# Macaron transformer block: three late token ranges, first q/k rows picked by matmuls, outputs transposed, eight banks in one pool

**Trace summary.** One profiled execution on the slowest core, in us unless ns is written; L12 is line 12 of the kernel. 1 busy time (PEld: TensorE's weight loads), 2 busy tenths in 40 slices (PEclk: granted clock), 3 DMA queues, 4 the chain that ended last, 5 costly groups with the idle time before them and its releaser, 6 DMA issues. The chain is left out here.

```text
span 246.2 us, 4434 instructions; the slowest of 8 cores (242.5 to 246.2 us)
## 1 busy us (share of the span) xinstructions
PE 230.7 (94%) x1599; PEld 130.0 (53%) x1607; DVE 159.6 (65%) x353; ACT 133.2 (54%) x258; POOL 56.5 (23%) x88
## 2 busy tenths in 40 slices
PE   7859999997999999999999999999998999998994
PEld 2447898784545323333533523233353458896893
DVE  4697735428839756599899899999433215755242
ACT  2545622630126533475568769868689963802360
POOL 4634454471022010100100100100110002750281
PEclk9999999999579655799999999999999999999999
DMA  6971000143014400001000000000001100002002
GB/s 141 253 230 35 4 0 0 31 139 122 0 37 115 126 14 1 6 20 24 3 23 18 8 0 4 1 3 0 0 14 28 31 0 23 4 0 85 0 3 91
DMA packets 10071, 10.07 MB, mean 41 GB/s; under 512 B 2512, under 2 KB 9104, under 8 KB 10048
## 3 DMA queue, kind: packets, MB, share of 16 engines
q1 hardware_dynamic: 10048, 9.76, 14.7%
HBM read 5.83 MB, written 2.82 MB: 35 GB/s over the span
## 5 line engine op out<-in xcount | busy, mean ns | idle before, releaser
L813 ACT ACTIVATE probs<-banks 128x512 f32<-128x512 f32 (+1 forms) x160 | 78.5, 593 | 32.4 <-PE banks L1113 28.8
L939 DVE TENSOR_REDUCE maxima<-banks 128x1 f32<-128x512 f32 (+3 forms) x128 | 66.5, 583 | 15.4 <-PE banks L1113 13.1
L708 POOL TENSOR_TENSOR h_lo<-h_sb,h_hi 128x512 fp32r<-128x512 f32 x24 | 30.5, 1289 | 51.9 <-ACT h_hi L780 51.6
L1149 PE MATMUL o_ps<-probs,v_aug 128*32 128x512 f32 (+3 forms) x384 | 41.2, 520 | 0.2
L978 PE MATMUL banks<-x_hi,w_hi 128*128 128x512 f32 x96 | 38.1, 404 | 3.2 <-DVE x_lo L894 3.2
L1100 PE MATMUL banks<-k_rows,q_rows 27*128 27x512 bf16 (+3 forms) x192 | 37.3, 358 | 2.6 <-DMA k_rows<-k_rows_dram 1.7
L978 PE MATMUL banks<-x_lo,w_hi 128*128 128x512 f32 x96 | 36.9, 393 | 0.3 <-issue 0.3
L1100 PE MATMUL banks<-q_rows,k_rows 30*128 30x512 bf16 (+3 forms) x192 | 33.2, 343 | 1.0 <-DVE x_lo L894 0.7
L911 DVE TENSOR_TENSOR h_sb<-act_sb,banks 128x512 f32<-128x512 f32 x24 | 16.3, 685 | 22.0 <-PE banks L978 15.0
L939 DVE TENSOR_REDUCE maxima_own<-banks 128x1 f32<-128x384 f32 (+2 forms) x64 | 26.5, 481 | 2.0 <-PE banks L1113 1.9
L780 ACT CAST h_hi<-h_sb 128x512 fp32r<-128x512 f32 x24 | 14.7, 619 | 19.9 <-DVE h_sb L911 19.7
(11 more groups left out here) (85 smaller groups left out, 221.6 us busy)
## 6 DMA issues: line engine op xcount, KB each, us to landing
o_c<-o_t SPq DMA_DIRECT2D x32, 32.0 KB
out<-x SPq DMA_DIRECT2D x4, 256.0 KB, 2.3
q_rows_dram<-qk_parts SPq DMA_DIRECT2D x6, 144.0 KB, 2.3
k_rows_dram<-qk_parts SPq DMA_DIRECT2D x6, 144.0 KB, 2.5
q_rows<-q_rows_dram SPq DMA_DIRECT2D x8, 108.0 KB
k_rows<-k_rows_dram SPq DMA_DIRECT2D x8, 108.0 KB
w_f<-w_gate SPq DMA_DIRECT2D x3, 256.0 KB, 5.6
w_f<-w_up SPq DMA_DIRECT2D x3, 256.0 KB, 6.4
```

Of the source, the lines that this page charges most:

```text
L708: nc.gpsimd.tensor_tensor(h_lo[:, m, :], h_sb[:, m % 3, :], h_hi[:, m, :], ALU.subtract).then_inc(hlo_done, 1)
L813: nc.scalar.activation(probs[:, unit % PROBS, j, 0:n], bank(("S", a, u, j))[:, 0:n], ACT.Exp).then_inc(exp_done, 1)
L939: last = nc.vector.tensor_reduce(to, bank(("MX", a, u, j))[:, o:o + n], AX_X, ALU.max)
L1149: last = nc.tensor.matmul(o_ps[ROWS * j:ROWS * (j + 1), f:f + n], v_aug[:, t, g * HPG + j, :], probs[:, (E0[a] + u) % PROBS, j, o:o + n], ...
```

**Old kernel.**

| what | value |
|---|---|
| time, median of 3 runs | 246.15 us (245.87 to 246.51) |
| profiled execution: its own time | 248.39 us |
| profiled execution: span of the slowest core | 246.2 us (all cores 242.5 to 246.2) |
| mean granted TensorE clock of that core | 0.936 (all cores 0.934 to 0.948) |
| TensorE matmuls busy | 230.7 us (94%) |
| VectorE busy | 159.6 us (65%) |
| ScalarE busy | 133.2 us (54%) |
| GpSimd busy | 56.5 us (23%) |

**Task.**

```python
def ffn(x, w_gate, w_up, w_down):        # hidden 768, integer weights / 127
    h = silu(x @ wg.T) * (x @ wu.T)
    return h @ wd.T

def attn(x, wq, wk, wv, wo, head_dirs, scale):   # 16 heads; q, k: 3 dims, v: 16 dims
    q3, k3, v = split(x @ wq), split(x @ wk), split(x @ wv)
    q_on_dir = einsum('bhtd,hd->bht', q3, head_dirs)
    k_on_dir = einsum('bhtd,hd->bht', k3, head_dirs)
    scores = einsum('bhtd,bhsd->bhts', q3, k3) * scale + q_on_dir[..., :, None] * k_on_dir[..., None, :]
    scores = where(causal, scores, -inf)
    return merge_heads(softmax(scores) @ v) @ wo

x = x + 0.5 * ffn(layernorm(x))
x = x + attn(layernorm(x))
x = x + 0.5 * ffn(layernorm(x))          # x: (8, 1024, 256) float32
```

**Patch.** The second chunk is cut in two ranges of 256 tokens from attention on, so there are three late ranges (512, 256, 256 tokens), each with its own attention groups, output projection, layernorm and feed-forward; the q/k and v products stay by chunk. Score pieces are packed into banks by `packed()`. For the first chunk, the DRAM store and reload of the q/k rows is replaced: 24 matmuls with 0/1 selection matrices put the parts at their rows, and VectorE and ScalarE copy them out; the row layout of a head is now three times ten rows (nine part products and one row of the maximum), 30 rows for both kinds of scores. The attention output is transposed on TensorE (OT), normalized on VectorE with the reciprocal of its sums, and transposed back (TO), in place of DMAs and spreading matmuls; the output projection adds up in two steps. All eight PSUM banks are one pool and PV takes a bank of it for each group. The low parts of the last feed-forward are made by VectorE instead of GpSimd, the second feed-forward of the three late ones uses the tanh form as the first does, six warming matmuls are added, and the scheduler has new ranks (BUSY from 56 to 69) and a second rule for fillers (LOW). The core of the diff:

```diff
-BANKS = 7
+BANKS = 8
 PREFIX = 3
-BY_TANH = (False, False, True, False)
+BY_TANH = (False, False, True, True, False)
 PIECES = 3
-BLOCKS = 8
-RS_ROWS = 64
-WARMING = (22, 6)
+WARMING = (22, 12)
...
+LATE = ((0, 4), (4, 6), (6, 8))
+NR = len(LATE)
+CHUNK_OF = tuple(lo // TPC for lo, _ in LATE)
+TILES = ((0, 4), (4, 8), (0, 4), (4, 8), *LATE)
+NLN, NQ = len(TILES), 2 + NR
...
+def packed(strips):
+
+    units = []
+    for strip in strips:
+        for unit in units:
+            if sum(s[2] for s in unit) + strip[2] <= CHUNK and unit[0][3] == strip[3]:
+                unit.append(strip)
+                break
+        else:
+            units.append([strip])
+    out = []
+    for unit in units:
+        o, pieces, masks = 0, [], []
+        for t, f, n, masked, at in unit:
+            pieces.append((t, f, n, o))
+            masks += [o // P + at] if masked else []
+            o += n
+        out.append((tuple(pieces), tuple(masks)))
+    return out
...
+    for r, (lo, hi) in enumerate(LATE):
+        f = CHUNK_OF[r] * TPC
+        strips = [(k, span(r).start, (hi - lo) * P, False, 0) for k in range(lo)]
+        strips += [(k, (k - f) * P, (hi - k) * P, True, 0) for k in range(lo, hi)]
+        units.append(packed(strips))
...
+                if (engine == "tensor" and ("BR",) in ready_at and order[engine][-1][0] != "FI" and pick_banks(1)
+                        and recent() < RANK["LOW"] * self.WINDOW / 100):
+                    fill(engine)
+                    continue
...
+            if q < NQ - 1:
+                add("gpsimd", ("HL", q, m), 119 + 2.27 * cols, 1, after=[("HH", q, m)])
+            else:
+                add("vector", ("HL", q, m), 76 + 1.04 * cols, 1, after=[("HH", q, m)])
...
+        if c == 0:
+            for g in range(NG):
+                for of_k in range(2):
+                    add("tensor", ("RR", g, of_k), 680 if of_k else 1, RANK["RR"] - of_k, after=[("Q3", c), ("PK",)], banks=1)
+                    add("scalar" if of_k else "vector", ("RW", g, of_k), 480 if of_k else 610, 0.5,
+                        after=[("RR", g, 1)], frees=[(("RR", g, of_k), None)])
...
+        add("tensor", ("OT", a), 120 * tiles, RANK["OT"], after=[("O", a)], banks=1)
+        add("vector", ("RC", a), 90 + 26 * tiles, 0.5, after=[("OT", a)])
+        add("vector", ("ON", a), 65 + 0.52 * cols, 0.5,
+            after=[("RC", a)] + [("TO", b, k) for b in old for k in range(KC)], frees=[(("OT", a), None)])
         if g % 2:
             k = g // 2
-            add("vector", ("RC", c, k), 480, 1, after=[("OM", b, j) for b in (a - 1, a) for j in range(HPG)])
-            add("tensor", ("RB", c, k), 900, 1, after=[("RC", c, k), ("SP",)], banks=1)
-            add("vector", ("ON", c, k), 610, 0.5, after=[("RB", c, k)], frees=[(("RB", c, k), None)])
-    for c in range(NCH):
-        for h in range(2):
-            add("tensor", ("WO", c, h), 1720, RANK["WO"][c], after=[("ON", c, k) for k in range(KC)], banks=1)
-            add("vector", ("WR", c, h), 600, 1, after=[("WO", c, h)], frees=[(("WO", c, h), None)])
+            add("tensor", ("TO", r, k), 120 * tiles, RANK["TO"], after=[("ON", a)], banks=1)
+            add("scalar", ("TC", r, k), 64 + 0.84 * cols, 1,
+                after=[("TO", r, k)] + [("WO", b, HALVES[2 + b] - 1, KC - 1) for b in old], frees=[(("TO", r, k), None)])
+            for h in range(HALVES[2 + r]):
+                add("tensor", ("WO", r, h, k), 870, RANK["WO"][r], after=[("TC", r, k)], banks=0 if k else 1)
...
-        o_ps = ctx.enter_context(nc.psum_tensor("o_ps", [P, CHUNK], F32))
-
-        q_dram = nc.dram_tensor("q_rows_dram", [NCH, PARTS, PARTS, HD3 * H, CHUNK], BF16).ap()
-        k_dram = nc.dram_tensor("k_rows_dram", [NCH, PARTS, PARTS, HD3 * H, CHUNK], BF16).ap()
+
+        rows_dram = nc.dram_tensor("rows_dram", [2 * HEAD_ROWS, SLOTS, CHUNK], BF16)
...
                 elif kind == "LD":
 
-                    c, j, of_k = k
+                    c, g, of_k = k
                     sp.wait_ge(rows_saved[c][of_k], SAVED)
-                    sp.wait_ge(rows_filled, 2)
-                    rows = (k_dram if of_k else q_dram)[c].rearrange("n m (j d g) t -> j (n m) d (g t)", j=HPG, d=HD3)
-                    to = (k_rows if of_k else q_rows)[ROWS * j:ROWS * j + ROW_MAX, c, :, :]
-                    sp.dma_start(to.rearrange("r g t -> r (g t)"), rows[j]).then_inc(rows_loaded[c][j], 16)
-                elif kind == "OM":
-
-                    a, j = k
-                    c, g = divmod(a, NG)
-                    sp.wait_ge(o_copied, a + 1)
-                    if c:
-                        sp.wait_ge(wo_ready, c * 2)
-                    r = (g % KC * HPG + j) * HD
-                    sp.dma_start(o_c[r:r + HD, g // KC, :],
-                                 o_t[a % 2][ROWS * j:ROWS * j + HD, :]).then_inc(o_moved[c][g], 16)
-                    r = g % KC * HPG + j
-                    sp.dma_start(sums[r:RS_ROWS:RS_ROWS // BLOCKS, c * KC + g // KC, :],
-                                 o_t[a % 2][ROWS * j + HD:ROWS * j + HD + 1, :].rearrange(
-                                     "p (b n) -> p b n", b=BLOCKS)).then_inc(o_moved[c][g], 16)
+                    sp.wait_ge(rows_filled, 16 * 3)
+                    head = HD3 * SLOTS
+                    rows = rows_at(of_k, g * HPG * head, [[head, HPG], [1, ROWS]])
+                    sp.dma_start((k_rows if of_k else q_rows)[:, c, g, :], rows).then_inc(rows_loaded[c][g], 16)
...
+                elif kind == "PK":
+
+                    nc.gpsimd.memset(pads[:], 0.0).then_inc(picks_set, 1)
+                    nc.gpsimd.memset(pick[:], 0.0).then_inc(picks_set, 1)
+                    pool.wait_ge(picks_set, 2)
+                    spots = pads[:, 0:HPG * HD3].rearrange("p (j d) -> p j d", d=HD3)
+                    nc.gpsimd.affine_select(out=spots, in_=spots, compare_op=ALU.not_equal, fill=-1.0, base=1 - SLOTS,
+                                            pattern=[[-ROWS, HPG], [-SLOTS, HD3]], channel_multiplier=1).then_inc(picks_set, 1)
+                    for d in range(HD3):
+                        for of_k in range(2):
+                            first, step = 8 + d * SLOTS, PARTS if of_k else 1
+                            pool.wait_ge(picks_set, 3 + d * 2 + of_k)
+                            at = pick[K0 * of_k:K0 * (of_k + 1), first:first + NG * P].rearrange("p (h r) -> p h r", r=ROWS)
+                            at = at[:, :, 0:step * (PARTS - 1) + 1:step]
+                            nc.gpsimd.affine_select(out=at, in_=at, compare_op=ALU.not_equal, fill=1.0, base=-d,
+                                                    pattern=[[-HD3, NG * HPG], [0, PARTS]],
+                                                    channel_multiplier=1).then_inc(picks_set, 1)
+                    pool.wait_ge(picks_set, PICKS)
...
+                elif kind == "RW":
+
+                    g, _ = k
+                    act.wait_ge(rows_picked, 2 * g + 2)
+                    if g == 0:
+                        act.wait_ge(pads_summed, 1)
+                    nc.scalar.activation(k_rows[:, 0, g, :], bank(("RR", g, 1)), ACT.Identity,
+                                         bias=pads[:, HPG * HD3:HPG * HD3 + 1]).then_inc(k_placed, 1)
...
+                elif kind == "RW":
+                    g, _ = k
+                    if g == 0:
+                        dve.wait_ge(picks_set, PICKS)
+                        nc.vector.tensor_reduce(pads[:, HPG * HD3:], pads[:, 0:HPG * HD3], AX_X, ALU.add).then_inc(pads_summed, 1)
+                    dve.wait_ge(rows_picked, 2 * g + 1)
+                    nc.vector.tensor_copy(q_rows[:, 0, g, :], bank(("RR", g, 0))).then_inc(q_placed, 1)
...
+                elif kind == "HL":
+
+                    q, m = k
+                    dve.wait_ge(hhi_done, q * MH + m + 1)
+                    dve.wait_ge(y_done, Y0[q - 1] + (m + 1) * HALVES[q - 1])
+                    n = cols_of(norm_of(q))
+                    nc.vector.tensor_tensor(h_lo[:, m, 0:n], h_sb[:, m % 3, 0:n], h_hi[:, m, 0:n],
+                                            ALU.subtract).then_inc(last_low, 1)
                 elif kind == "RE":
...
                 elif kind == "RC":
-                    c, kc = k
-                    for g in (kc * 2, kc * 2 + 1):
-                        dve.wait_ge(o_moved[c][g], MOVED)
-                    nc.vector.reciprocal(sums[:, c * KC + kc, :], sums[:, c * KC + kc, :]).then_inc(inv_done, 1)
+                    a, = k
+                    n = cols_of(4 + a // NG) // P
+                    dve.wait_ge(o_turned, a + 1)
+                    turned = bank(("OT", a)).rearrange("p (i j r) -> p i j r", j=HPG, r=ROWS)[:, 0:n, :, HD]
+                    nc.vector.reciprocal(inverse[:, a % 2, 0:n, :], turned).then_inc(inv_done, 1)
                 elif kind == "ON":
-                    c, kc = k
-                    dve.wait_ge(inv_spread, c * KC + kc + 1)
```

(119 more changed lines are left out.)

429 lines of the change are left out of this document (243 added, 186 removed), and 12 rows, old and new, of the table RANK.

**Forecast.** TensorE was taken to bound the kernel nearly everywhere. The terms were clock, row wait, end idle, selection matmuls and fillers: 246.15 - 9 - 1.7 - 2.5 + 5 + 3 = 241 us, range 234.5 to 247.5.

**Effect.** The kernel now needs 9.9% less time.

The changed kernel takes 221.95 us (median of 4 runs, 221.52 to 222.23) against 246.33 us: a ratio of 0.9009, 95% interval 0.898 to 0.9038, faster by 24.4 us. In some executions of these kernels single cores, or a whole die (down to 0.78 to 0.86), run at a lower granted clock than the rest, so of each kernel only the comparable executions are set against each other, and cores at the clock that each had.

The account below looks back on a forecast made before the run.

Parts of the forecast that it names:

- the clock: Where range 0 goes from q/k product to score maxima: about 9 of 15.5 us of lost clock come back.
- the idle time: TensorE's waits: 1.7 us for the first range's rows and some 2.5 us after 220 us come back.
- That term: TensorE's work: likely 5 us added by selection matmuls and about 3 us by fillers.
- Where TensorE is bound, and where the clock fell: TensorE bounds nearly everywhere; granted clock 0.57 from 60 to 72 us and 0.51 from 81 to 102 us.
- What kept the clock: In range 0's stretch, rows without DRAM store and reload plus more full-array fillers return about 9 us of clock.
- the rows that no longer pass through DRAM: First range's q/k rows: scores may start several us sooner, and TensorE's wait of 1.7 us goes.
- more fillers: The order puts more full-array fillers into thin stretches, adding about 3 us on TensorE, an estimate.
- The added work on TensorE: 24 selection matmuls up to 7.5 us, likely 5; fillers about 3 us; spreading matmuls against transposes no net.
- that step: On TensorE 64 spreading matmuls (8.0 us) go and 48 transposes come, as many as take 7.9 us: no net.
- The half-width products: On TensorE, twice as many products at half width cost under 1 us more.
- the end: Last feed-forward, 256 tokens, low parts on VectorE: some 2.5 of 4.8 us of TensorE idle after 220 us go.
- The rival's case: Clock falls in range 0's maxima all the same, added TensorE work stands uncovered: about 250 us; slower given 0.16.

**Why the prediction had the right sign and far too small a size.**

**The main cause.** The kernel is bound by TensorE (busy 230.7 of 246.2 us before, 212.2 of 219.7 us after), and the change gave TensorE back time in three ways, in the spans of the slowest cores 246.2 and 219.7 us: 14.0 us of clock that had not been granted (the mean clock went from 0.936 to 0.992), 8.0 us of idle time (15.5 to 7.5 us), and 4.5 us of work at full clock (214.9 to 210.4 us). What brings most of it, as far as the runs show, is the work in three late ranges and in an order made for them: with all the new parts but two late ranges the kernel took 241.63 us, with three and an order found by the same search 230.64 us, and with the change's own order 221.95 us. Of the single parts only the selection matmuls were taken out alone (2.2 us). The prediction forecast 241 us (234.5 to 247.5); measured were 221.95 us. It had about 9 us for the clock, 4.2 us for the idle time, and for the work it had 8 us more instead of 4.5 us less. That term, off by 12.5 us, is the step that failed worst; the clock was too small by 5.0 us and the idle time by 3.8 us.

**Where TensorE is bound, and where the clock fell: right.** In the kernel before, the clock stood at about half (0.51 to 0.57, the 1.2 GHz level) where range 0 goes from its q/k rows to its score maxima, 15.5 us of lost full-speed time in two stretches (60 to 72 and 81 to 102 us). In the changed kernel both stretches read 1.00. Those are figures of the slowest cores; on the other seven of the kernel before the first stretch read 0.86 to 1.00 and the second 0.55 to 0.60, on one 0.88. The Trainium skill, TensorE: Matmul & The Clock Gate, Part 1, has two states for the engine's clock, 1.2 and 2.4 GHz, with the higher one given to a busy engine; the traces agree on the two levels, but being busy didn't always keep the higher one (0.50 on a TensorE busy for 24.00 of 24 us, with two late ranges). It also warns that dense matmuls on three or more cores of a die bring the clock to 13/16; in the compared executions of the change, with TensorE 96 to 97% busy on all eight cores of the one traced, the clock was 0.992 to 1.000, and this fall didn't come.

**What kept the clock: named wrongly.** The prediction gave it to two things, the rows that no longer pass through DRAM and more fillers. With the rows put back through DRAM, the first score matmul started at 59.3 instead of 53.8 us, so the rows do let the scores start sooner, but the changed kernel took 224.16 us instead of 221.95 us, and its clock was still 0.970 to 0.992: about 2 us. More fillers in the kernel before (31 instead of 9) gave 246.64 us against 242.93 us of the kernel before beside it, with clocks no higher, in one comparable execution each. The changed kernel has no filler at all. What the runs show in their place is the whole of the schedule: a new order alone, for the kernel before, left clocks of 0.942 to 0.978; with two late ranges and an order of its own some cores still fell to half clock for some 30 us (239.7 us against 226.2 us on a core that did not), with three ranges and the same search the loss was 7 us at most (clocks 0.970 to 1.000), and with the change's own ranks it was under 2 us (0.992 to 1.000). Being busy isn't enough: the core that fell was busy for 24.00 of 24 us at a clock of 0.50, and for the 3 us before its fall. Nor is fuller packing of the score matmuls the whole of it: with at most three heads side by side instead of four the clocks were still 0.971 to 1.000. Which work, one way or the other, tips the clock was not isolated and stays open.

**The added work on TensorE: wrong in sign.** The prediction added 5 us for the selection matmuls, 3 us for fillers and nothing for the rest. The 24 selection matmuls hold TensorE for 2.9 us, the fillers are gone (2.0 us before, 0 after), and the transposes take 8.4 us against the 8.0 us of the spreading matmuls that they replace (that step was right). The half-width products were to cost under 1 us more: in the last feed-forward they cost nothing (48 of them 5.76 us against 11.27 us at full width), over the whole kernel the gate and up products, together with those for q, k and v, hold TensorE for 61.2 us with three ranges and 59.3 us with two, 1.9 us more. The term that was missing, put at nothing without a reason, is the score work. It uses 27 to 30 rows of the array for one head, and four heads on four groups of rows can run side by side. Three ranges, with an order made for them, put more of it side by side: in the order that the scheduler makes, the runs of score matmuls fell from 144 to 116, those of a single head from 59 to 22. At least one score matmul was running for 53.9 us before (some of it at half clock), 49.9 us in the reordered kernel before at a clock of 0.978, 48.6 us with two ranges, 44.5 us with three ranges and the same search, and 40.4 us in the change. That this is a cause and not a by-product was shown by allowing at most three heads side by side, with the same parts and ranks (143 runs): 50.0 us of score work and a core span of 231.7 us, against 40.4 and 218.2 us, both at a clock of 1.000. Of the 13.5 us of span, 9.6 us are the score work; the order shifts with the edit and brings 11 fillers (3.0 us) and 2.3 us more of mask additions. The Trainium skill, TensorEngine Tiling (Array Packing), Theoretical Speedup, gives up to a fourfold gain for a small dimension of at most 32; the traces bear out its direction, and no run here measured the factor by itself.

**The idle time: half seen.** The prediction took back 1.7 us of waits for the rows, which are gone, and 2.5 us at the end. The end gave 1.2 us (4.8 us behind 220 us before, 3.5 us behind 200 us after), though the low parts did get cheaper as forecast (439 ns for 256 columns on VectorE; on GpSimd 1289 ns for 512, twice the columns). The larger part lay where the prediction had not looked: 4.1 us in many small gaps between 60 and 200 us, 1.0 us from 20 to 60 us, and 1.7 us at the start. Each is short in the list of waits; the windows (95.3 of 98 us busy, then 98.0) show them at once.

**Which part of the change did it.** On cores near full clock the steps are: a new order for the kernel before, 235.3 to 234.5 us; the new parts with two ranges, to 226.2 us, of which some 4 us go with a clock of 0.994 instead of 0.978; three ranges, to 222.4 us, of which some 1 us goes with the clock; and the change's own ranks over those of the same search, to 218.2 us. The selection matmuls, taken out of the changed kernel, were worth 2.2 us. The rest of the second step, between the outputs turned on TensorE, the pool of eight banks and the low parts on VectorE, was not taken apart. On top comes the clock of the slowest core: the kernel before took 235.3 us on a core at 0.983 and 246.2 us at 0.936, 11 us, and the two-range kernel 226.2 us at 0.994 and 239.7 us at 0.929, 13.5 us. The ladder is only as good as the search behind it, since another order for two ranges might do better than the one that ran.

**The rival's case** (the clock falls all the same, and 250 us) didn't come about for the change, but the two-range kernel shows that it was a real one: 241.63 us with the selection matmuls, the turned outputs and the pool of eight banks.

**What to carry to other kernels.**

Where small matmuls use a fraction of the array's rows, count how many run side by side before costing them: the time in which at least one of them runs falls (50.0 to 40.4 us) while the mean ns of one stays the same. Don't add up the busy times of groups that overlap. A finer division of late work (here 256 tokens instead of 512) cost TensorE little (1.9 us of gate and up products), and gave the scheduler the pieces to close gaps and to fill the array. When a trace shows a stretch at half clock, take its whole loss (15.5 us here) as an upper bound of what a better order can return of the clock, and don't count on fillers put into the old order to return it: here 22 more returned nothing.

**What the runs showed that had not been expected.**

- In one execution of the two-range kernel, cores with the same program and data of the same kind took 226.2 us (clock 0.994) and 239.7 us (0.929). The fall began between 75 and 78 us on a TensorE that was busy for the 3 us before it and for 24.00 of the 24 us behind it.
- Limiting the score matmuls to three heads side by side left their mean duration at 273 and 329 ns and raised the time in which at least one of them runs from 40.4 to 50.0 us; the span rose by 13.5 us.
- 22 more fillers in the kernel before used 4.9 us more of TensorE (6.9 against 2.0 us); in the one comparable pair the time was 3.7 us longer and the clock no higher.
